# The last turns of a graph kernel's segment sum: one pick of four on ScalarE, row copies on GpSimd, adds straight out of PSUM

**Profiler page.** One profiled execution on the slowest core, in us unless ns is written; L12 is line 12 of the kernel. 1 busy time (PEld: TensorE's weight loads), 2 busy tenths in 40 slices (PEclk: granted clock), 3 DMA queues, 4 the chain that ended last, 5 costly groups with the idle time before them and its releaser, 6 DMA issues.

```text
span 1643.1 us, 34388 instructions
## 1 busy us (share of the span) xinstructions
PE 711.8 (43%) x8542; PEld 485.2 (30%) x8558; DVE 1245.9 (76%) x3617; ACT 415.0 (25%) x1281; POOL 1127.8 (69%) x1188
## 2 busy tenths in 40 slices
PE   4578876000043325656665554122323222222566
PEld 2323332000022213434443332122222222222565
DVE  8589997889983337776776776588877777777888
ACT  0000001553221112221221221233333333333555
POOL 7777777777777777777777774777777777777000
PEclk9999998555575568676767787555555555555555
DMA  4165000885233336666666666422222222222135
GB/s 51 45 176 136 14 14 19 211 208 139 55 71 71 67 67 117 117 117 116 117 120 113 119 117 123 101 52 52 52 52 52 52 52 52 52 51 51 52 116 147
DMA packets 467574, 143.90 MB, mean 88 GB/s; under 512 B 312537, under 2 KB 467259, under 8 KB 467504
## 3 DMA queue, kind: packets, MB, share of 16 engines
q1 hardware_dynamic: 395594, 109.59, 28.6%
q0 software_dynamic: 37632, 19.54, 9.1%
q10 hardware_dynamic: 34278, 14.16, 3.1%
HBM read 81.69 MB, written 61.48 MB: 87 GB/s over the span
## 4 chain that ended last, share of the span: by engine, by line
POOL 67%; issue 24%; DVE 5%; DMA 1%; DVEq 1%; PE 1%; ACT 0%; POOLq 0%; SPq 0%; ACTq 0%
POOL xs L534 23%; POOL edges L534 22%; POOL nodes L534 22%; DVE pick L974 2%; DVE nodes L988 2%; DMA edges<-in_dst 1%; DVEq L980 1%; DMA nodes<-x_and_last_edge,idx 0%; PE bank L1326 0%; DVEq L332 0%; DMA xs<-running_max,idx 0%; DVE pick L730 0%; DVE nodes L970 0%; PE bank L1309 0%; ACT nodes L1161 0%
## 5 line engine op out<-in xcount | busy, mean ns | idle before, releaser
L534 POOL DMA_INDIRECT xs<-running_max,idx x392 | 379.8, 969 | 138.3 <-issue 119.2
L534 POOL DMA_INDIRECT edges<-in_x,edges x392 | 374.7, 956 | 127.3 <-issue 124.7
L534 POOL DMA_INDIRECT nodes<-x_and_last_edge,idx x392 | 371.4, 948 | 123.4 <-issue 123.4
L1345 PE MATMUL bank<-step_rows,pick 128*128 128x32 bf16 x7056 | 211.5, 187 | 411.8 <-DVE pick L730 348.8
L1309 PE MATMUL bank<-nodes,scr 128*128 128x256 f32 x588 | 227.7, 545 | 230.5 <-DVE nodes L825 197.2
L1345 PEld LDWEIGHTS bank<-step_rows,pick 128*128 128x128 bf16 x7056 | 200.1, 104 | 423.5 <-ACT step_rows L1212 231.8
L1309 PEld LDWEIGHTS bank<-nodes,scr 128*128 128x128 f32 x588 | 151.5, 274 | 303.8 <-issue 189.6
L730 DVE TENSOR_SCALAR pick<-node_of,edges 128x512 bf16<-128x512 f16 x592 | 175.7, 361 | 15.5 <-PE bank L1282 8.9
L1282 PE MATMUL bank<-pick,edges 128*128 128x512 bf16 x576 | 150.5, 384 | 44.1 <-DVE pick L730 42.4
L1326 PE MATMUL bank<-nodes,scr 128*128 128x256 f32 x196 | 82.4, 562 | 201.1 <-ACT nodes L1161 201.1
L730 DVE TENSOR_SCALAR pick<-node_of,rel 128x512 bf16<-128x512 f16 x392 | 139.2, 356 | 0.2
(11 more groups left out here) (171 smaller groups left out, 1175.9 us busy)
## 6 DMA issues: line engine op xcount, KB each, us to landing
x_h_gain_of_edge<-nodes SPq DMA_DIRECT2D x147, 128.0 KB, 2.8
scr<-x_h_gain_of_edge SPq DMA_DIRECT2D x49, 384.0 KB
x_and_last_edge<-scr ACTq DMA_DIRECT2D x48, 264.0 KB
nodes<-segment_masks SPq DMA_DIRECT2D x98, 128.0 KB
nodes<-in_x SPq DMA_DIRECT2D x48, 256.0 KB
out<-nodes SPq DMA_DIRECT2D x48, 256.0 KB
x_plus_h<-nodes SPq DMA_DIRECT2D x35, 256.0 KB, 2.3
nodes<-x_plus_h SPq DMA_DIRECT2D x35, 256.0 KB, 3.3
```

The lines of the kernel that those rows point to most:

```text
L534: pool.indirect_dma_start(rows(k), None, table, bass.IndirectOffsetOnAxis(ap=index[:, c:c + 1], axis=0)).then_inc(landed, 16)
L1345: ins = pe.matmul(sum_ps[f][:, (q * H4 + h) * D:(q * H4 + h + 1) * D], pick[:, f, q, h * P:(h + 1) * P], step_rows[:, f, q, w * D:(w + 1) ...
```

**Old kernel.**

- time, median of 3: 1646.42 us (1645.16 to 1647.25)
- the profiled execution: 1644.86 us
- its span: 1643.1 us
- VectorE busy: 1245.9 us (76%)
- GpSimd busy: 1127.8 us (69%)
- TensorE matmul busy: 711.8 us (43%)
- ScalarE busy: 415.0 us (25%)
- chain that ended last: GpSimd 67%, issue 24%, VectorE 5%, DMA 1%

**Task.**

```python
def _L1_gnn_ref(h, src, dst):
    msg_sum = jax.ops.segment_sum(h[src], dst, num_segments=n)
    deg = jax.ops.segment_sum(jnp.ones_like(dst, dtype=h.dtype), dst, num_segments=n)
    return msg_sum / jnp.maximum(deg, 1.0)[:, None]
h = jnp.maximum(_layernorm(x, axis=-1), 0.0)
x = x + _L0_gnn_ref(h, edge_index, edge_attr_32, W1, b1, W2, b2)
h = jnp.maximum(_layernorm(x, axis=-1), 0.0)
x = x + _L1_gnn_ref(h, src, dst)
```

**Change tried.** It has five parts, all for the turns from J - 1 = 48 on unless said otherwise:

- The fourth `pick` of each half is made by ScalarE in two activations: |node - rel| (`Abs`) into one of two bf16 buffers in `scr` (`apart`), then `Relu(1 - that)` into `pick`. VectorE makes the other three.
- `step_rows` is filled by GpSimd (four `tensor_copy` a half) in place of ScalarE.
- `sums_out` and ScalarE's copies to it are gone. VectorE adds straight from the bank, each add followed by a pick of the next turn, and TensorE waits for the adds of the half before it writes the bank again.
- VectorE loads the tile words of all turns from 46 on before the third phase and keeps them. A word now holds eight tiles (a first tile of 9 bits and seven differences of 3), as the chunk words do; before, it held four.
- The building of the tile table early in the kernel has more VectorE operations, for the eight tiles of a word.

```diff
-        sums_out = [scr[:, 6 * EW + f * GW:6 * EW + (f + 1) * GW] for f in range(2)]
+        apart = [scr[:, 6 * EW + f * EW:6 * EW + (f + 1) * EW].bitcast(BF16) for f in range(2)]
...
-        def tile_in(word, q):
-            v = word >> (8 * min(q, 2)) & 255 if q else word & 255
-            return (v + (word >> 24) if q == 3 else v).with_bounds(min_val=0, max_val=NT - 1)
+        def tile_in(word, n):
+            first = word % (1 << FIELD)
+            more = word // (1 << FIELD + (n - 1) * BITS) if n else 0
+            return (first + (more % (1 << BITS) if n < NB - 1 else more) if n else first).with_bounds(min_val=0, max_val=NT - 1)
+
+        def tile_at(eng, word, n):
+            v = cols(nodes, tile_in(word, n) * TW, TW)
+            eng.lower_ap(v)
+            return v
...
+            pool.wait_ge(parts_ready, J)
+            for t, f in late_halves()[:-2]:
+                word = step_word(pool, t + 1) if f == 0 else word
+                rows = [chunk_rows(word, f * HALF + q) for q in range(HALF)]
+                pool.wait_ge(sum_ready[f], t + 1)
+                for q in range(HALF):
+                    ins = pool.tensor_copy(step_rows[:, f, q, :], rows[q])
+                ins.then_inc(pool_rows[f], 1)
...
             for n in range(1, NB):
-                ins = dve.tensor_scalar(step_bits[:, :, n], step_bits[:, :, n], FIELD + (n - 1) * BITS, None,
-                                        ALU.logical_shift_left)
+                ins = dve.tensor_scalar(tile_bits[:, :, n], step_bits[:, :, n], -1.0, float(n), ALU.mult, ALU.add)
             link(ins)
...
+            for bits in (step_bits, tile_bits):
+                for n in range(1, NB):
+                    ins = dve.tensor_scalar(bits[:, :, n], bits[:, :, n], FIELD + (n - 1) * BITS, None,
+                                            ALU.logical_shift_left)
             link(ins)
...
+            for bits, first, table in ((step_bits, a_row[:, :, 0], steps), (tile_bits, tile_bits[:, :, 0], tile_steps)):
+                for n in range(1, NB):
+                    link(dve.tensor_tensor(bits[:, :, 0] if n < NB - 1 else table[:, :],
+                                           first if n == 1 else bits[:, :, 0], bits[:, :, n], ALU.bitwise_or))
...
-            words_ahead = {t: [tile_word(dve, t, f) for f in range(2)] for t in (J - 3, J - 2)}
-            late_words = [tile_word(dve, t, f) for t, f in late_halves()[:KEPT]]
+            tiles_of_turn = {t: tile_word(dve, t) for t in range(J - 3, M)}
...
-            def add_at(k, q, v):
-                t, f = late_halves()[k]
+            def add_at(t, n):
+                f, q = n // HALF, n % HALF
+                v = tile_at(dve, tiles_of_turn[t], n)
                 if q == 0:
-                    dve.wait_ge(sums_copied[f], t - (J - 2))
-                dve.wait_ge(added, t * NB + f * HALF + q)
-                dve.tensor_tensor(v, v, sums_out[f][:, q * TW:(q + 1) * TW], ALU.add).then_inc(added, 1)
+                    dve.wait_ge(sum_ready[f], t + 1)
+                dve.wait_ge(added, t * NB + n)
+                dve.tensor_tensor(v, v, sum_ps[f][:, q * TW:(q + 1) * TW], ALU.add).then_inc(added, 1)
...
-            halves = late_halves()
-            for k, (t, f) in enumerate(halves):
-                more = k + 2 < len(halves)
-                if more:
-                    dve.wait_ge(sum_ready[f], t + 1)
-                for q in range(HALF):
-                    place = place_of(k - 1, q) if k else None
-                    if more:
-                        pick_at(t + 1, f * HALF + q)
-                    if k:
-                        add_at(k - 1, q, place)
-                if k and k - 1 + KEPT < len(halves):
-                    late_words.append(tile_word(dve, *halves[k - 1 + KEPT]))
-            for q in range(HALF):
-                add_at(len(halves) - 1, q, place_of(len(halves) - 1, q))
+            for t in range(J - 1, M):
+                for n in range(NB if t < M - 1 else HALF):
+                    add_at(t, n)
+                    if n % HALF < HALF - 1 and (t + 1 < M - 1 or t + 1 < M and n < HALF):
+                        pick_at(t + 1, n)
...
-            for t, f in late_halves():
-                word = step_word(act, t + 1) if f == 0 and t < M - 1 else word
+            for k, (t, f) in enumerate(late_halves()[:-2]):
+                n = (t + 1) * NB + f * HALF + HALF - 1
+                act.activation(apart[f], node_of[:, :], ACT.Abs, bias=rel[:, n:n + 1], scale=-1.0).then_inc(apart_ready, 1)
                 act.wait_ge(sum_ready[f], t + 1)
-                if t > J - 1:
-                    act.wait_ge(added, (t - 1) * NB + (f + 1) * HALF)
-                act.activation(sums_out[f], sum_ps[f][:, :], ACT.Copy).then_inc(sums_copied[f], 1)
...
+                act.wait_ge(apart_ready, k + 1)
+                act.activation(pick[:, f, HALF - 1, :], apart[f], ACT.Relu, bias=1.0, scale=-1.0).then_inc(act_pick[f], 1)
...
             def sum_turn(i, halves=2, late=False):
                 for f in range(halves):
+                    if not (isinstance(i, int) and i == 0):
+                        pe.wait_ge(added, (i - 1) * NB + (f + 1) * HALF)
                     if late:
-                        pe.wait_ge(sums_copied[f], i - (J - 1))
-                    elif not (isinstance(i, int) and i == 0):
-                        pe.wait_ge(added, (i - 1) * NB + (f + 1) * HALF)
-                    pe.wait_ge(rows_ready[f], i + 1)
+                        pe.wait_ge(act_pick[f], i - (J - 1))
+                        pe.wait_ge(pool_rows[f], i - (J - 1))
+                    else:
+                        pe.wait_ge(rows_ready[f], i + 1)
                     pe.wait_ge(pick2_ready[f], i + 1)
```

More of the change, by code:

```diff
@@ L9 @@
 I32 = mybir.dt.int32
-U32 = mybir.dt.uint32
 ALU = mybir.AluOpType
@@ L67, in gnn_kernel @@
     FIELD, BITS = 9, 3
-    KEPT = 28
     assert D == Q and IN == 3 * D and HID == 2 * D and TAIL % NB == 0 and 0 < TP < P and J % 2 == 1
@@ L71, in gnn_kernel @@
     assert 32 <= FULL and J < M and J <= P and STEPS <= 2 * 512 and STEPS % 2 == 0 and DFIRST < J
-    assert NT <= 256 and HALF == 4
     assert C <= 1 << FIELD and NB <= 1 << BITS and STEPS - NB + HALF >= C + NT - 1
@@ L99, in gnn_kernel @@
         steps = sb("steps", [1, M], I32)
-        tile_words = sb("tile_words", [1, 2 * M], U32)
+        tile_steps = sb("tile_steps", [1, M], I32)
         pick = sb("pick", [P, 2, HALF, TILE], BF16)
@@ L276, in gnn_kernel @@
         rows_ready, out_stored = sems("rows_ready"), sem("out_stored")
-        sums_copied = sems("sums_copied")
+        act_pick, pool_rows, apart_ready = sems("act_pick"), sems("pool_rows"), sem("apart_ready")
         pool_held, sp_held = sem("pool_held"), sem("sp_held")
@@ L328, in tile_of, with tile_word @@
             return (i * NB + n - chunk_of(word, n)).with_bounds(min_val=0, max_val=top)
-        def tile_word(eng, t, f):
+        def tile_word(eng, t):
             _, v = nc.values_load_multi_w_load_instructions(
-                tile_words[0:1, 2 * t + f:2 * t + f + 1], engines=(eng.engine,), min_val=0, max_val=(1 << 31) - 1,
-                skip_runtime_bounds_check_because="the word was packed from four tiles")
+                tile_steps[0:1, t:t + 1], engines=(eng.engine,), min_val=0, max_val=(1 << FIELD + (NB - 1) * BITS) - 1,
+                skip_runtime_bounds_check_because="the word was packed from these fields")
             return v[0]
-        def tile_in(word, q):
-            v = word >> (8 * min(q, 2)) & 255 if q else word & 255
-            return (v + (word >> 24) if q == 3 else v).with_bounds(min_val=0, max_val=NT - 1)
+        def tile_in(word, n):
[6 more added lines that the diff above has]
+            return v
         def late_halves():
@@ L576, in _, with chunk_rows @@
                 gather(lambda k: rows2[r][:, k, :], cand_dram, idx, j, gathered2[r])
+            def chunk_rows(word, n):
+                v = cols(parts, chunk_of(word, n) * (3 * D), 3 * D)
+                pool.lower_ap(v)
+                return v
+            pool.wait_ge(parts_ready, J)
[6 more added lines that the diff above has]
+                ins.then_inc(pool_rows[f], 1)
         @block.vector
@@ L643, in _ @@
             ins.then_inc(hot_ready, 1)
-            a_row, step_bits = (before.rearrange("p j c -> p (j c)")[0:1, k * STEPS:(k + 1) * STEPS].bitcast(I32).rearrange(
-                "a (m r) -> a m r", r=NB) for k in range(2))
+            a_row, step_bits, tile_bits = (
+                before.rearrange("p j c -> p (j c)")[0:1, k * STEPS:(k + 1) * STEPS].bitcast(I32).rearrange(
+                    "a (m r) -> a m r", r=NB) for k in range(3))
             link(dve.tensor_copy(a_row, a_b[0:1, :].rearrange("a (m r) -> a m r", r=NB)))
@@ L648, in _ @@
             link(dve.tensor_tensor(step_bits, a_row, a_row[:, :, 0:1].to_broadcast([1, M, NB]), ALU.subtract))
```

(45 more changed lines are left out.)

**Estimate beforehand.** VectorE was taken to set the pace in the last turns. With a half at 1.77 us, 48 times 0.31 gave minus 15 us, less 2 for pipeline fill and slower picks: 13 us, so 1633 us, range 1621 to 1655.

**After the run.** The kernel now needs 0.83% less time.

| | before | after |
|---|---|---|
| time, median | 1645.79 us (1645.07 to 1647.25, 4 runs) | 1633.22 us (1628.84 to 1634.25, 4 runs) |
| ratio | | 0.9917, 95% interval 0.9897 to 0.9938 |
| the profiled execution, its span | 1644.86, 1643.1 us | 1628.84, 1627.0 us |
| VectorE busy | 1245.9 us | 1238.1 us |
| GpSimd busy | 1127.8 us | 1173.1 us |

What follows compares the result with a forecast made beforehand.

Steps and rivals of the forecast that it cites:

- word loads and other issue: VectorE's last turns: what lifts a half from 1.88 us of picks and adds to the 2.08 us seen before.
- the moved pick: Late halves: one pick in four leaves VectorE, so a half has three pairs, 1.41 us, and an add without a pick.
- the slower picks and the fill: Last turns: 2 us taken off the gain for filling the pipeline and slower picks beside a busy GpSimd.
- GpSimd's copies: Late halves: four copies of 96 columns on GpSimd take 0.8 to 1.2 us and hide behind the adds.
- the adds out of PSUM: Late halves: ScalarE loses its copy and adds read the bank, closing a second loop; no gain counted on VectorE.
- The lone add: Late halves on VectorE: the add left without a pick takes 0.21 us, from 0.29 less a 0.16 overlap, rounded up.
- The register arithmetic: Late halves on VectorE: more arithmetic for each tile's place puts pairs at about 0.50 us and a half at 1.77.
- its strongest way to the other side: Late halves: arithmetic holds pairs at 0.61 us, lone add near 0.41, a half 2.24, total 1654 us; slower given 0.32.
- The loop through TensorE: Late turns: adds, TensorE's start, matmuls and signal back take 3.39 us for two halves, 1.70 each.
- The tables: Early in the kernel: the few more table operations run beside GpSimd's gathers and cost nothing.

**Why the prediction was right, and where its sum was not.**

The prediction gave 1633 us, and the kernel took 1633.2 us. Its outcome was right, and so was what bounds the last turns: VectorE. The terms behind the number were off, and they cancelled. Its gain had two parts. For word loads and other issue between VectorE's pairs (a pick and an add) it counted 0.20 us a half, 9.6 us in 48 halves; keeping the words gave 5.5. For the moved pick, less the slower picks and the fill, it counted 3.3 us; the pick, less the cost of GpSimd's copies, gave 0.9. For the adds out of PSUM it counted nothing on VectorE; that step gave 7.2. That the sum of 13 us met the measured 12.6 is luck.

**Main cause.** In the 51 late halves after GpSimd's last gather, VectorE sets the pace, and its half fell from 2.08 to 1.83 us: 48 halves took 100.0 us before and 87.9 us after. With start and end, the last stretch (from the last pick ahead of these halves to the end of the execution) fell from 109.7 to 96.0 us, 13.7 us. Changed one part after another, it gave:

| kernel | last stretch | step |
|---|---|---|
| before | 109.7 us | |
| tile words of eight tiles, all kept in registers | 104.2 us | -5.5 |
| also adds straight out of PSUM, beside the picks of the same half, no copy by ScalarE | 96.9 us | -7.2 |
| also row copies by GpSimd in place of ScalarE | 98.9 us | +2.0 |
| also the fourth pick by ScalarE (the kernel after) | 96.0 us | -2.9 |

So two parts made the gain, the word loads taken out and the adds out of PSUM, and together they give 12.8 of the 13.7 us. The moved pick, with the row copies that had to leave ScalarE for it, gives 0.9 us. The steps hold in this order, and each rests on one trace. The kernel with the first two parts alone measured 1633.0 us, ratio 0.9934 (0.9911 to 0.9957); the whole change has 0.9917 (0.9897 to 0.9938). The intervals overlap. But beside the 1633.0 us, on the same chip, the whole change with 51 small operations added took 1628.7 us, and the kernel before 1642.5, so a gain of a few us from the last two parts isn't excluded.

**The word loads: right in kind.** The prediction put the difference between 1.88 and 2.08 us a half down to "word loads and other issue". Before, 23 loads of 0.31 us stood between the first 24 late halves, which took 53.7 us against 46.3 us for the 24 behind them. With all words kept, the first 24 took 46.8 us. The price depends on the place: 0.30 us for each load before (6.9 us for 23), and with the loads put back into the kernel after 0.18 us each (4.1 us for 23), because VectorE stands there between two adds anyway and part of the load fits in. Before, the 0.20 us from the fourth add to the pick behind it became about 0.4 or 0.7 with a load; with the loads put back, the 0.39 us from add to add became 0.46 or 0.74. Of the 6.9 us the last stretch kept 5.5: the usual half without a load took 1.95 us with eight-tile words and 1.88 with four-tile words, the 24 halves behind took 0.8 us more in all, and start and end 0.6.

**The adds out of PSUM: missed.** The prediction counted the removed copy for ScalarE alone and gave VectorE nothing for it. It was the largest step, 7.2 us. 5.0 of it is pace: with adds out of the copy in SBUF and eight-tile words a half took 1.95 us, with adds out of PSUM 1.84 us, both with four picks. Of these 5.0 us, 3.4 (0.07 a half) only take back what the eight-tile words had cost: between the first add of a half and the pick behind it, 0.28 us fell to 0.20, and with the four-tile words of before it was 0.20 to 0.22 in the old order. Most of the rest is pairs of 0.46 us in place of 0.47. The other 2.2 us are start and end, above all the end. As the adds no longer run a half behind the picks, 8 of them are left without a pick in place of 13, and are done 3.0 us after the first of them starts in place of 4.6. ScalarE's last copy was not waited for: it was done at 1633.3 us, and the adds that read it began at about 1634.2. Three things changed together here: the adds read PSUM, they stand in another order among the picks, and TensorE waits for them in place of the copy. No run separates them, so how much the way out of PSUM gives by itself stays open.

The Trainium skill, "VectorE: DVE Perf Modes", in its rules for kernel authors, says of elementwise work on a matmul's output either to accept the base rate, 1x, with the source in PSUM, or to copy it out first if many operations will read it. The traces agree with reading in place: here each sum is read once, and the add of 128 columns took 0.28 us from PSUM and 0.29 us from SBUF, so the copy made no add shorter.

**The lone add: mis-sized, 0.21 us forecast, 0.39 measured.** The prediction took three pairs and an add that holds VectorE for 0.21 us. But each add waits for the add before it, as both may hit the same tile. With a pick between them that wait is hidden; between the fourth add of a half and the first of the next there is none. The trace of before had the price: its last 13 adds, with no pick between them, took 4.41 us, 0.34 from one to the next. The trace after shows two adds in 0.67 us, the second 0.39 after the first, and 51 small operations of 0.17 us put into just that gap cost nothing (last stretch 95.3 us against 96.0). The 0.05 us above 0.34 come only where a half begins, with the add waiting for its bank's sum too; that the sum was ready 0.42 us earlier in one half and 0.08 in the next made no difference. So a removed pick of 0.26 us gives back 0.07: four pairs of 0.46 are 1.84 us, three pairs and 0.39 are 1.77. That is also the shortest half seen in the kernel after.

The Trainium skill, "VectorE: DVE Perf Modes", in "The DRAIN you can't avoid", says that eight copies with a semaphore behind each took as long as eight with one at the end (13.88 us), so the semaphore costs nothing there. Those copies are of over 1.7 us each by that figure, an estimate. For the short adds here the measurement differs and decides: an add that waits for the add just before it starts 0.31 to 0.39 us after it, while an independent pick starts 0.20 us after an add.

**The register arithmetic: feared, absent in the kernel after.** The prediction took pairs as 0.50 us for more arithmetic on each place, and named 0.61 us a pair, 1654 us, as its strongest way to the other side. The pairs stayed at 0.46 us. In the loop, where a pair took 0.61 us, the pick's address is computed at run time too; in the late turns it is fixed. That this makes the difference was not tried alone. The arithmetic is not free everywhere: in the old order of picks and adds, eight-tile words cost the 0.07 us a half told above. Three pairs of 0.50 and the lone add of 0.21 are 1.71 us, not the 1.77 that the prediction put. Its pairs were too long and its lone add too short: 1.77 us forecast, 1.83 measured.

**GpSimd's copies: hidden as forecast, but not free.** The four copies of a half took mostly 0.9 to 1.03 us, inside the forecast 0.8 to 1.2, and ended before the adds. They cost VectorE 0.04 us a half all the same: with GpSimd copying, a half with four picks took 1.88 us against 1.84 with ScalarE copying, 2.0 us in the last stretch. The prediction had put this and the filling of the pipeline at 2 us together; start and end in fact gained 1.7 us (what lies outside the 48 halves took 9.7 us before and 8.1 after).

The Trainium skill, "SBUF — State Buffer", section "SBUF: two separate sides", says that GpSimd and VectorE share one pair of ports under an exclusive lock, which VectorE needs for an operation in a two-port mode or with two SBUF inputs, the latter only against a GpSimd operation that reads SBUF, as these copies do. The traces agree in direction: with four picks on VectorE, one that starts 0.01 us behind the start of GpSimd's copies took 0.40 us in place of 0.35, and 89 of 196 took 0.36 or 0.37. The mode that the picks ran in isn't in the traces. A full block for the length of a copy, 0.28 us, isn't seen in the picks: the longest in the kernel after took 0.47 us.

**The loop through TensorE: not the limit, but closer than forecast.** The prediction put it at 3.39 us for two halves, below VectorE's pace. In the turn after that starts at 1573.56 us it is about 3.57: from the first add of a half to the end of its last 1.74, from there to TensorE's first matmul 0.33 where 0.15 was forecast, its matmuls 1.46, and the sum ready 0.08 ahead of the next add. Where VectorE did stand waiting, for the last bank, the add came 0.04 us behind the matmuls, so 0.04 of the 0.08 is slack, against a turn of 3.61 us. A lone add of 0.21 us would therefore not have brought a half under about 1.78 us (an estimate, half of 3.57).

**The tables.** With more operations for eight-tile words, VectorE's next work begins at 34.99 us in place of 33.14, beside GpSimd's gathers, which run to 1518 us before and 1516 after, and nothing of it shows in the last stretch. Their effect on the time was not tried alone.

**What to carry to other kernels.**

Where one engine paces a short repeated chain, look at what it does between its operations: taking out 23 register loads of 0.3 us, and reading the sums in place with the adds right behind them, was worth 12.8 us, the quarter of the picks taken away 2.9. Then ask which loop comes next: here TensorE's was within 0.04 us of setting the pace itself. Before an operation is moved off that engine, ask what wait it was hiding: the pick of 0.26 us between two dependent adds gave back 0.07, and its move brought in a helper that cost 0.04. Build the parts one at a time; the two that need no third engine gave 12.8 of the 13.7 us of the last stretch.

**What the runs showed of the hardware.**

- A load of one word into VectorE's registers takes 0.31 us and, between picks and adds, cost VectorE 0.30 us in one order and 0.18 us where it stood between two adds that wait for each other.
- An add (128x128 f32) that waits for the one before it follows after 0.31 to 0.36 us, and after 0.39 where it waits for its bank's sum too; an operation that doesn't wait, after 0.20 us. A 0.17 us operation between two adds 0.39 us apart is free.
- GpSimd's copy of 128x96 bf16 took 0.28 us in the mean, ScalarE's 0.27 to 0.28; VectorE's picks beside GpSimd's copies took up to 0.47 us in place of 0.35.
